# A first layer whose high and low weights are one 320-column operand, added up on VectorE

## Chip, cores, metric

One core of one Trainium2 chip. The metric is the device time of one execution in microseconds (us).

## What is computed

Four residual updates of `x` (2 x 256 rows of 512): quantised attention to a context, a mixture of low-rank experts, an attention to the same context, and a dense layer with low-rank updates. The change lies in the second, the mixture:

```python
h = xf @ gw1.T + gb1                       # 512 rows, 32 hidden
h = relu(layernorm(h) * ln_gamma + ln_beta)
gates = h @ gw2.T + gb2                    # 8 experts
top_v, top_i = top_k(gates, 2)
top_g = softmax(top_v)
allowed = counts(top_i) <= capacity
w = sum of top_g of the allowed choices, per expert
main = xf @ weight.T
tmp = xf @ lora_A                          # 8 experts x rank 16
lora = (tmp * w) @ lora_B / R
x = x + main + lora
```

`xf` is the layer norm of the rows after the first update.

## The kernel before

The kernel is one straight program per engine; the order on each engine is written out by hand, and semaphores join the engines. The 512 rows are four tiles `t` of 128. Every float32 operand of a matmul is split into a high part in the format that TensorE takes and a low part, the rest; a product is then three matmuls, high x high, high x low, low x high (the helper `three`). Tensors with `_h` and `_l` are these parts. ScalarE makes the high parts, VectorE or POOL the low ones.

Names that the rest needs:

- `base(t)`, `x1(t)` (L775, L782, VectorE): the first update. `base` needs the column sums of the context (`column_sums`, L1072), `x1` the integer matmuls (`quantised`, L1080).
- `turn(ln, t)` (L1092): four transposes of a row tile `y` into a PSUM bank. `yT_evac` (L529, ScalarE) writes `yT_h` from it, `rows_low` (L802, VectorE) `yT_l`.
- `first_layer(t)` (L1096 on): `yT` of a tile times `la`, the 32 columns of `gw1` and 128 of `lora_A` side by side (LA = 160). For each of the four 128-row pieces one matmul with `la_h` and one with `la_l` (L1106, L1107), then four with `yT_l` and `la_h` (L1110), all added into the same 160 columns of PSUM. Two tiles share a bank (`LA_BANK`, `la_cols`).
- `router_in(t)` (VectorE, L856 to L860): from the 32 hidden columns in PSUM, scaled by the row scale `nrs` (`row_scale`, L798) and with the bias, into `hraw`; then the statistics of the layer norm, whose variance goes to `ve`. POOL takes the inverse root of all four at once (L332, `inverse_root(4 * NT, NT)`), VectorE makes `hb` (L874), PE transposes it (L1256), ScalarE makes `hr`, PE the gates (L1260), VectorE the top two and `onehot`, PE the counts (L1266), VectorE the weights and `tmpw`, `tmp` times the weights (L902).
- `tmp_evac(t)` (L534, ScalarE): copies the 128 other columns to `tmp`.
- `main(t, ks)`: for each piece k of `ks` the three matmuls of `weight` into bank t; 16 pieces in all. `turn_experts(i)` (L1156) transposes `tmpw`, `lora(t)` (L1129 to L1132) adds the experts to bank t, and `x2(t)` (L915) adds bank t to the rows.
- `fold(m)` (L1145): four times six matmuls that multiply out the low-rank part of the last layer; `fold_evac` copies them on ScalarE. `queries` (L1177 to L1183) follows.
- Row tile 0 of the next layer norm: `row_bias(LN3, 0)` (L792, VectorE), `rows(LN3, 0)` (L498, ScalarE), `turn(LN3, 0)`.
- Queues behind POOL's root: `add_bias_rows(3)`, the low parts of `eb` and `lb`, which `fold` and `lora` wait for. SP holds the load of `bias` back until the last `first_layer`.

PE's order around the change:

```python
main(0, range(2, KT)); main(1, range(2, KT)); main(3, range(1)); main(2, range(1))
pe.wait_ge(S["hn_ready"], 1)
main(2, range(1, 2))
pe.wait_ge(S["hr_ready"], 1)
main(2, range(2, KT))
pe.wait_ge(S["onehot"], 1)
```

Of the kernel before, what the change touches and what calls it, by code (L numbers as in the profile page):

```python
# [88 lines left out]
def two_blocks(nc, x_d, ctx_d, ctxT_d, wq_d, wk_d, wT_d, la_d, lb_d, w1T_d, a_d, b_d, bias_d, vecs_d, out_d):  # L89
    es = ExitStack()  # L90
    with es:
# [71 lines left out]
        tmp = sb("tmp", [P, NT, ER])  # L163
# [27 lines left out]
        hb = sb("hb", [P, NT, HID])  # L191
# [16 lines left out]
        def V(name, rows=slice(0, P)):  # L208
# [7 lines left out]
            hb_ready hn_ready onehot gmax_ready tmpw_ready x2_ready weff_sum q_lo nbias p_lo x3_ready out_ready  # L216
# [49 lines left out]
        def la_cols(t):  # L266
            return bank[LA_BANK[t // 2]][:, t % 2 * SEQ:t % 2 * SEQ + LA]

# [43 lines left out]
        def _(pool):  # L312
# [107 lines left out]
            inverse_root(4 * NT, NT)  # L420
# [38 lines left out]
        def _(act):  # L459
# [151 lines left out]
            tmp_evac(0)  # L611
            tmp_evac(1)
# [74 lines left out]
        def _(dve):  # L687
# [156 lines left out]
            res_statistics(LN2, 2, "x1_ready")  # L844
            rows_low(LN2, 3)
# [6 lines left out]
            def router_in(t):  # L852

                dve.wait_ge(S["la_done"], t // 2 * 2 + 2)
                dve.wait_ge(S["nrs_ready"], t + 1)
                stt(hraw[:, t, :], la_cols(t)[:, 0:HID], nrs[:, t:t + 1], V("gb1"), ALU.mult, ALU.add).then_inc(S["hb_ready"], 1)  # L856
                dve.wait_ge(S["hb_ready"], t + 1)
                own.then(nc.vector.bn_stats(hst[:, t, :], hraw[:, t, :]))
                own.then(nc.vector.bn_aggr(hmv[:, t, :], hst[:, t, :]))
                ts(ve[:, 4 * NT + t:4 * NT + t + 1], hmv[:, t, 1:2], EPS, None, ALU.add).then_inc(S["var_ready"], 1)  # L860

            router_in(0)
# [37 lines left out]
            for t in range(NT):  # L900
                dve.wait_ge(S["tmp_sb"], t + 1)
                tt(tmpw[:, t, :].rearrange("p (e r) -> p e r", r=RANK), tmp[:, t, :].rearrange("p (e r) -> p e r", r=RANK),  # L902
                   wne[:, t, :].unsqueeze(2).to_broadcast([P, EXPERTS, RANK]), ALU.mult).then_inc(S["tmpw_ready"], 1)
# [104 lines left out]
        def _(pe):  # L1008
# [87 lines left out]
            def first_layer(t):  # L1096
                if t == 0:
                    pe.wait_ge(S["la_hi"], 1)
                    pe.wait_ge(S["la_lo"], 1)
                    pe.wait_ge(S["base_ready"], TPB)  # L1100
                if t == 2:
                    pe.wait_ge(S["base_ready"], NT)
                to = la_cols(t)
                pe.wait_ge(S["yT_hi"], t + 1)
                for k in range(KT):
                    mm(to, yT_h[:, k, t, :], la_h[:, k, :], start=k == 0, stop=False)  # L1106
                    mm(to, yT_h[:, k, t, :], la_l[:, k, :], start=False, stop=False)  # L1107
# [153 lines left out]
            main(2, range(2, KT))  # L1261
# [106 lines left out]
```

## Time and profile before

| | us |
|---|---|
| median of 3 runs | 111.72 (111.53 to 112.85) |
| the profiled execution, its own time | 111.71 |
| its span, first to last instruction | 109.9 |

The span is what the rows below divide up; the rest of the time lies around it. All start times are us from the span's start. PE is TensorE's matmul, DVE VectorE, ACT ScalarE, POOL GpSimd. A matmul's row lasts longer than it holds the engine, since matmuls are pipelined: the spacing of the starts is what one costs in a stream.

### The profile page before, as it was taken

The numbers are of one execution on the slowest core, as the hardware profiler recorded it, in microseconds if no ns is written. First come the engines' busy times: TensorE is split into PE (matmuls) and PEld (weight loads), VectorE is DVE, ScalarE is ACT, GpSimd is POOL, SyncE is SP. The second block draws the span as 40 slices with busy tenths as digits, with TensorE's granted clock in tenths as the row PEclk, the third lists the DMA queues.
The fourth block names the chain that finished last, engine by engine and source line by source line (L and its number), as shares of the span: only waits on it lengthen the run. The fifth ranks groups of instructions, "written<-read, shape, count | busy, mean of one in ns | idle before, by whom it ended". The sixth has DMA issues, their size and how long they took to land.

```text
span 109.9 us, 1783 instructions
## 1 busy us (share of the span) xinstructions
PE 104.6 (95%) x607; PEld 85.7 (78%) x609; DVE 72.1 (66%) x214; ACT 66.0 (60%) x125; POOL 77.0 (70%) x78
## 2 busy tenths in 40 slices
PE   5999799999899999999999999999999999999990
PEld 5987575589368886778779999987887888888890
DVE  0379999999897983939954091029366884785441
ACT  4442984999977595391778698259973342543200
POOL 4199434996993659996996999999999646246000
PEclk9999999999999999999999999999999999999999
DMA  2989999999500002820000000000000000001152
GB/s 72 269 293 327 420 417 413 408 420 385 244 12 0 6 0 45 320 116 0 0 0 9 0 0 3 0 0 0 6 0 0 0 0 0 0 0 40 61 191 95
DMA packets 4185, 12.57 MB, mean 114 GB/s; under 512 B 592, under 2 KB 848, under 8 KB 3664
## 3 DMA queue, kind: packets, MB, share of 16 engines
q1 hardware_dynamic: 4176, 12.45, 30.2%
q8 instruction: 5, 0.08, 0.3%
q14 instruction: 4, 0.03, 0.1%
HBM read 11.40 MB, written 1.05 MB: 113 GB/s over the span
## 4 chain that ended last, share of the span: by engine, by line
PE 77%; DVE 7%; DMA 6%; SPq 3%; ACT 2%; issue 1%; POOL 1%; DVEq 0%
PE bank L1015 13%; PE bank L1017 13%; PE bank L1016 13%; DMA wk<-in_wk 6%; PE bank L1092 6%; PE bank L1034 5%; PE bank L1145 5%; PE bank L1177 4%; PE bank L1183 3%; PE bank L1178 3%; PE bank L1202 2%; PE bank L1080 2%; PE bank L1072 1%; SPq L272 1%; DVE bank L856 1%
## 5 line engine op out<-in xcount | busy, mean ns | idle before, releaser
L332 POOL TENSOR_TENSOR rstd<-ve,mhalf 128x1 f32<-128x1 f32 (+2 forms) x12 | 8.8, 737 | 14.6 <-DVE ve L736 12.1
L802 DVE TENSOR_TENSOR yT_l<-bank,yT_h 128x512 fp32r<-128x512 f32 x12 | 8.2, 690 | 9.5 <-ACT yT_h L529 9.5
L529 ACT CAST yT_h<-bank 128x512 fp32r<-128x512 f32 x12 | 6.9, 587 | 7.2 <-PE bank L1092 7.2
L356 POOL TENSOR_TENSOR cT_l<-cT,cT_h 128x512 fp32r<-128x512 f32 x8 | 10.3, 1305 | 0.0
L356 POOL TENSOR_TENSOR ctx_l<-ctx,ctx_h 128x512 fp32r<-128x512 f32 x8 | 10.1, 1304 | 0.0
L498 ACT ACTIVATE y<-res,nb,rstd 128x512 f32<-128x512 f32 x8 | 6.4, 816 | 4.7 <-DVE nb L792 4.7
L722 DVE BATCH_NORM_STATS2 st<-res 128x6 f32<-128x512 f32 x12 | 8.2, 687 | 0.1
L1177 PE MATMUL bank<-yT_h,m_h 128*128 128x256 f32 x32 | 8.1, 286 | 0.0
L1178 PE MATMUL bank<-yT_h,m_l 128*128 128x256 f32 x32 | 8.0, 283 | 0.0
L1092 PEld LDWEIGHTS bank<-ident,y 128*128 128x128 f32 x48 | 5.5, 140 | 2.7 <-ACT y L504 1.6
L1092 PE MATMUL bank<-ident,y 128*128 128x128 f32 x48 | 7.3, 278 | 0.2
L1015 PE MATMUL bank<-weff_h,yT_h 128*128 128x512 f32 (+1 forms) x20 | 7.2, 361 | 0.0
L1015 PE MATMUL bank<-wT_h,yT_h 128*128 128x512 f32 x16 | 7.0, 438 | 0.0
L1017 PE MATMUL bank<-weff_h,yT_l 128*128 128x512 f32 (+1 forms) x20 | 7.0, 349 | 0.0
L1016 PE MATMUL bank<-weff_l,yT_h 128*128 128x512 f32 (+1 forms) x20 | 7.0, 348 | 0.0
L1015 PE MATMUL bank<-ctx_h,p_h 128*128 128x512 f32 x16 | 6.6, 414 | 0.0
L351 POOL TENSOR_SCALAR cq<-cu 128x1024 bf16<-128x1024 uint8 x4 | 4.2, 1045 | 3.5 <-ACT cu L475 2.8
L1015 PE MATMUL bank<-cT_h,q_h 128*128 128x512 f32 x16 | 6.5, 403 | 0.0
L695 DVE TENSOR_TENSOR wq_l<-wq,wq_h 128x512 fp32r<-128x512 f32 x4 | 2.8, 712 | 5.3 <-ACT wq_h L462 5.3
L1017 PE MATMUL bank<-wT_h,yT_l 128*128 128x512 f32 x16 | 6.3, 394 | 0.0
L1017 PE MATMUL bank<-ctx_h,p_l 128*128 128x512 f32 x16 | 6.3, 394 | 0.0
L1177 PEld LDWEIGHTS bank<-yT_h,m_h 128*128 128x128 f32 x32 | 6.1, 191 | 0.2 <-issue 0.2
(187 smaller groups left out, 339.4 us busy)
## 6 DMA issues: line engine op xcount, KB each, us to landing
ctx<-in_ctx SPq DMA_DIRECT2D x4, 512.0 KB, 9.2
cT<-in_ctxT SPq DMA_DIRECT2D x2, 1024.0 KB, 6.2
wq<-in_wq SPq DMA_DIRECT2D x4, 256.0 KB, 5.2
wk<-in_wk SPq DMA_DIRECT2D x4, 256.0 KB, 5.7
x<-in_x SPq DMA_DIRECT2D x2, 512.0 KB, 7.5
wT<-in_wT SPq DMA_DIRECT2D x1, 1024.0 KB, 14.1
w1T<-in_w1T SPq DMA_DIRECT2D x1, 1024.0 KB, 17.5
out<-res SPq DMA_DIRECT2D x3, 256.0 KB, 2.0
```

What stands on the lines that cost most here:

```text
L332: nc.gpsimd.tensor_tensor(rstd[:, i:i + n], ve[:, i:i + n], mhalf[:, 0:n], ALU.pow)\
L356: nc.gpsimd.tensor_tensor(lo, raw, hi.bitcast(F32), ALU.subtract).then_inc(S[lo_sem], 1)
L498: nc.scalar.activation(y[t][:], res[:, t, :], ACT.Identity, bias=nb[:, NB[ln] + t:NB[ln] + t + 1], scale=rstd[:, ln + t:ln + t + 1]).then_ ...
L529: nc.scalar.copy(yT_h[:, :, t, :], ln_bank(ln, t)[:].rearrange("p (k t) -> p k t", k=KT))\
L722: made[i] = own.mark(nc.vector.bn_stats(st[:, i, :], row))
L802: tt(yT_l[:, :, t, :], ln_bank(ln, t)[:].rearrange("p (k t) -> p k t", k=KT), yT_h[:, :, t, :].bitcast(F32), ALU.subtract).then_inc(S["yT_ ...
L1015: mm(out, sh, mh, start=first and i == 0, stop=False)
L1016: mm(out, sh, ml, start=False, stop=False)
L1017: ins = mm(out, sl, mh, start=False, stop=last and i == n - 1)
L1092: ins = nc.tensor.transpose(to[:, k * P:(k + 1) * P], y[t][:, k * P:(k + 1) * P], ident[:])
L1177: mm(to, m_h[:, k, cols], high[:, k, :], start=k == 0, stop=False)
L1178: mm(to, m_l[:, k, cols], high[:, k, :], start=False, stop=False)
```

## The change

`la_h` and `la_l` lie side by side in `la_both`, and one matmul takes both as a moving operand of 320 columns; its products lie in two halves of 160 columns in PSUM, one bank per tile. `router_in` first adds the two halves with a TENSOR_REDUCE on VectorE into `la_sum`, from which the hidden columns and, later, `tmpw` are read; ScalarE's four copies to `tmp` go. `router_in(0)` moves ahead of `rows_low(LN2, 3)`. On PE, a step of `main` moves ahead of the transpose of `hb`, the other steps between the router's matmuls are dealt out anew, and five matmuls of `fold(0)` stand among the transposes of the experts; `turn(LN3, 1)` stands ahead of all of `fold(3)`. On ScalarE `rows(LN3, 0)` goes ahead of `fold_evac(0)`.

```diff
-        la = sb("la", [P, KT, LA])
-        la_l = sb("la_l", [P, KT, LA], F32R, place["la"])
-        la_h = sb("la_h", [P, KT, LA], F32R)
+        la_both = sb("la_both", [P, 2, KT, LA], F32R)
+        la = sb("la", [P, KT, LA], F32, place["la_both"])
+        la_l, la_h = la_both[:, 0], la_both[:, 1]
...
-        tmp = sb("tmp", [P, NT, ER])
+        la_sum = sb("la_sum", [P, NT, LA])
...
-        OUT_BANK = (5, 4, 5, 4)
+        OUT_BANK = (5, 4, 0, 4)
...
-        LA_BANK = (6, 7)
-        HN_BANK, GATE_BANK, COUNT_BANK = 4, 5, 6
+        LA_BANK = (6, 5, 7, 4)
+        HN_BANK, GATE_BANK, COUNT_BANK = 6, 5, 6
...
-        def la_cols(t):
-            return bank[LA_BANK[t // 2]][:, t % 2 * SEQ:t % 2 * SEQ + LA]
+        def la_parts(t):
+            return bank[LA_BANK[t]][:, 0:2 * LA].rearrange("p (h c) -> p h c", h=2)
...
-            inverse_root(4 * NT, NT)
+            pool.wait_ge(S["hvar_ready"], NT)
+            nc.gpsimd.tensor_tensor(rstd[:, 4 * NT:5 * NT], ve[:, 4 * NT:5 * NT], mhalf[:], ALU.pow)\
+                .then_inc(S["rstd_ready"], 1)
...
-            def tmp_evac(t):
-                act.wait_ge(S["hb_ready"], t // 2 * 2 + 2)
-                nc.scalar.copy(tmp[:, t, :], la_cols(t)[:, HID:LA]).then_inc(S["tmp_sb"], 1)
...
+            rows(LN3, 0)
             fold_evac(0)
-            rows(LN3, 0)
...
+            def router_in(t):
+
+                dve.wait_ge(S["la_done"], t + 1)
+                nc.vector.tensor_reduce(la_sum[:, t, :], la_parts(t).rearrange("p h c -> p c h"), AX, ALU.add).then_inc(S["tmp_sb"], 1)
+                dve.wait_ge(S["nrs_ready"], t + 1)
+                dve.wait_ge(S["tmp_sb"], t + 1)
+                stt(hraw[:, t, :], la_sum[:, t, 0:HID], nrs[:, t:t + 1], V("gb1"), ALU.mult, ALU.add).then_inc(S["hb_ready"], 1)
...
+            row_scale(0)
+            row_scale(1)
+            router_in(0)
             rows_low(LN2, 3)
...
-            row_scale(0)
-            row_scale(1)
             row_sums()
...
-            router_in(0)
             router_in(1)
...
                 for k in range(KT):
-                    mm(to, yT_h[:, k, t, :], la_h[:, k, :], start=k == 0, stop=False)
-                    mm(to, yT_h[:, k, t, :], la_l[:, k, :], start=False, stop=False)
+                    mm(to, yT_h[:, k, t, :], la_both[:, :, k, :], start=k == 0, stop=False)
                 pe.wait_ge(S["yT_lo"], t + 1)
                 for k in range(KT):
-                    ins = mm(to, yT_l[:, k, t, :], la_h[:, k, :], start=False, stop=k == KT - 1)
+                    ins = mm(to[:, 1, :], yT_l[:, k, t, :], la_h[:, k, :], start=False, stop=k == KT - 1)
...
+            main(1, range(1))
+            turn(LN2, 2)
             main(0, range(1))
-            turn(LN2, 2)
-            main(1, range(1))
...
-            main(2, range(1))
+            main(2, range(2))
             pe.wait_ge(S["hn_ready"], 1)
...
-            main(2, range(1, 2))
+            main(2, range(2, KT))
...
-            main(2, range(2, KT))
+            main(3, range(1, KT))
...
-            fold(3, range(2))
             turn(LN3, 1)
-            fold(3, range(2, 6))
+            fold(3)
```

New waits of PE: `quantised(2)` on `m_lo`, `first_layer(1)` on `yT_lo` of tile 0, `first_layer(3)` and `main(0, ...)` on `x1_ready`, `main(1, ...)` on `wT_lo`; they name the readers of the banks that are used anew.

Three places show what moves. On PE, the first layers of tiles 2 and 3 before, from the transposes of row tile 3 on; bank 7 holds both:

```order
L1092 MATMUL bank3<-ident_126,y3_103 128x128 x4
L1106 MATMUL bank7<-la_h_73,yT_h_118 128x160
L1107 MATMUL bank7<-la_l_72,yT_h_118 128x160
...
L1110 MATMUL bank7<-la_h_73,yT_l_119 128x160 x4
L1106 MATMUL bank7<-la_h_73,yT_h_118 128x160
```

and now:

```order
L1089 MATMUL bank3<-ident_125,y3_102 128x128 x4
L1107 MATMUL bank7<-la_both_71,yT_h_117 128x320 x4
L1110 MATMUL bank7<-la_both_71,yT_l_118 128x160 x4
L1107 MATMUL bank4<-la_both_71,yT_h_117 128x320 x4
L1110 MATMUL bank4<-la_both_71,yT_l_118 128x160 x4
L1010 MATMUL bank1<-wT_h_66,yT_h_117 128x512
```

Eight short matmuls with `yT_h` have become four long ones, and tile 3 has a bank of its own.

On VectorE, from the low part of `yT` of tile 2 (first row) to the first `router_in`, before:

```order
L802 TENSOR_TENSOR yT_l<-bank,yT_h 128x4x128
L722 BN_STATS st<-res 128x6
L802 TENSOR_TENSOR yT_l<-bank,yT_h 128x4x128
L722 BN_STATS st<-res 128x6
L728 BN_AGGR mv<-st 128x2 x2
L736 TENSOR_SCALAR ve<-mv 128x1 x2
L798 TENSOR_SCALAR nrs<-rstd 128x1 x2
L770 TENSOR_SCALAR sa<-aqsum,con 128x4
L856 SCALAR_TENSOR_TENSOR bank<-bank,nrs,vecs 128x32
```

and now:

```order
L796 TENSOR_TENSOR yT_l<-bank,yT_h 128x4x128
L716 BN_STATS st<-res 128x6
L792 TENSOR_SCALAR nrs<-rstd 128x1 x2
L842 TENSOR_REDUCE la_sum<-bank 128x160
L845 SCALAR_TENSOR_TENSOR bank<-la_sum,nrs,vecs 128x32
L847 BN_STATS hst<-bank 128x6
L848 BN_AGGR hmv<-hst 128x2
L849 TENSOR_SCALAR ve<-hmv 128x1
L796 TENSOR_TENSOR yT_l<-bank,yT_h 128x4x128
L716 BN_STATS st<-res 128x6
L722 BN_AGGR mv<-st 128x2 x2
```

The row scales and `router_in(0)`, with its TENSOR_REDUCE, stand ahead of the low part of tile 3 (the second L796 row; the second L802 row before).

On PE from the counts to the transposes of `tmpw` (`wT` rows are `main`, `eb` rows `fold`, the `ones` rows the query bias), before:

```order
L1266 MATMUL bank6<-oh_154,ones_b_128 128x16 x4
L1015 MATMUL bank3<-wT_h_66,yT_h_118 128x512
L1016 MATMUL bank3<-wT_l_65,yT_h_118 128x512
L1017 MATMUL bank3<-wT_h_66,yT_l_119 128x512
L1045 MATMUL bank4<-ones_127,vq_132 128x1 x4
L1046 MATMUL bank4<-bdot_158,ones_127 128x1
L1156 MATMUL bank6<-ident_126,tmpw_122 128x128 x2
L1015 MATMUL bank3<-wT_h_66,yT_h_118 128x512
L1016 MATMUL bank3<-wT_l_65,yT_h_118 128x512
L1017 MATMUL bank3<-wT_h_66,yT_l_119 128x512
L1156 MATMUL bank4<-ident_126,tmpw_122 128x128 x2
```

and now:

```order
L1268 MATMUL bank6<-oh_153,ones_b_127 128x16 x4
L1040 MATMUL bank4<-ones_126,vq_131 128x1 x4
L1041 MATMUL bank4<-bdot_157,ones_126 128x1
L1147 MATMUL bank7<-eb_h_88,ea_h_87 128x512
L1147 MATMUL bank7<-eb_l_78,ea_h_87 128x512
L1158 MATMUL bank6<-ident_125,tmpw_121 128x128 x2
L1147 MATMUL bank7<-eb_h_88,ea_l_76 128x512
L1147 MATMUL bank7<-eb_h_88,ea_h_87 128x512
L1158 MATMUL bank4<-ident_125,tmpw_121 128x128 x2
L1147 MATMUL bank7<-eb_l_78,ea_h_87 128x512
L1131 MATMUL bank0<-lb_h_115,tmpT_h_122 128x512
```

No step of `main` is left behind the counts; matmuls of `fold(0)` stand in their place, and the first `lora` row comes two rows behind the transposes.

## Rows read from the trace of the kernel before

**Rows 1.** Page, part 1: busy us (share of the span), instructions, of each engine.

```profile
PE 104.6 (95%) x607; PEld 85.7 (78%) x609; DVE 72.1 (66%) x214; ACT 66.0 (60%) x125; POOL 77.0 (70%) x78
```

**Rows 2.** Chain that ended last, 40 to 42 us: start, us, what.

```profile
40.41 1.03 POOL rstd L332
...
41.46 0.30 DVE hb L874
...
41.81 0.33 PE bank L1256
```

**Rows 3.** Timeline of PE, 25 to 27 us: start, us, line, operands, [idle before].

```profile
25.74 0.27 PE L1106 MATMUL bank<-la_h,yT_h 128*128 128x160 f32 x1
...
26.64 0.61 PE L1110 MATMUL bank<-la_h,yT_l 128*128 128x160 f32 x4
...
27.09 0.62 PE L1064 MATMUL bank<-ident_b,aq 128*128 128x128 bf16 x8
```

**Rows 4.** Timeline of PE, 48 to 60 us: `lora`, `fold`, `turn`, `queries`.

```profile
48.38 0.40 PE L1129 MATMUL bank<-lb_h,tmpT_h 128*128 128x512 f32 x1
...
51.15 0.39 PE L1145 MATMUL bank<-eb_h,ea_h 128*128 128x512 f32 x1
...
54.06 0.66 PE L1092 MATMUL bank<-ident,y 128*128 128x128 f32 x4
...
57.78 0.30 PE L1177 MATMUL bank<-yT_h,m_h 128*128 128x256 f32 x1
...
59.72 1.12 PE L1183 MATMUL bank<-yT_l,m_h 128*128 128x256 f32 x8
```

**Rows 5.** Timeline of DVE, 28 to 41 us.

```profile
28.61 0.75 DVE L775 SCALAR_TENSOR_TENSOR res<-bank,con,x 128x512 f32<-128x512 f32 x1 [0.41 <-PE bank L1072]
...
33.45 0.69 DVE L722 BATCH_NORM_STATS2 st<-res 128x6 f32<-128x512 f32 x1
...
34.80 0.69 DVE L802 TENSOR_TENSOR yT_l<-bank,yT_h 128x512 fp32r<-128x512 f32 x1 [0.66 <-ACT yT_h L529]
...
35.41 0.68 DVE L722 BATCH_NORM_STATS2 st<-res 128x6 f32<-128x512 f32 x1
...
36.41 0.21 DVE L798 TENSOR_SCALAR nrs<-rstd 128x1 f32<-128x1 f32 x2
...
36.72 0.25 DVE L856 SCALAR_TENSOR_TENSOR bank<-bank,nrs,vecs 128x32 f32<-128x32 f32 x1
...
37.53 0.26 DVE L856 SCALAR_TENSOR_TENSOR bank<-bank,nrs,vecs 128x32 f32<-128x32 f32 x1
...
40.17 0.16 DVE L860 TENSOR_SCALAR ve<-hmv 128x1 f32<-128x1 f32 x1
```

**Rows 6.** Groups of DVE by line and form: count, busy us, mean ns.

```profile
L926 DVE TENSOR_REDUCE sm<-bank 128x1 f32<-128x512 f32 x4 | 2.7, 681 | 0.0
...
L899 DVE TENSOR_REDUCE bank<-bank 128x32 f32<-128x64 f32 x1 | 0.2, 232 | 0.0
```

**Rows 7.** Timeline of PE, 41 to 45 us: `main`, gate, counts.

```profile
41.24 0.39 PE L1017 MATMUL bank<-wT_h,yT_l 128*128 128x512 f32 x1
...
42.68 0.41 PE L1260 MATMUL bank<-vecs,hr 128*128 128x32 f32 x2
...
44.17 0.40 PE L1017 MATMUL bank<-wT_h,yT_l 128*128 128x512 f32 x1
...
44.59 0.26 PE L1266 MATMUL bank<-oh,ones_b 128*128 128x16 bf16 x4
```

**Rows 8.** Timeline of POOL, 45 us: `lb_l`, the low part of `lb`.

```profile
45.12 1.27 POOL L356 TENSOR_TENSOR lb_l<-lb,lb_h 128x512 fp32r<-128x512 f32 x1
```

**Rows 9.** Timeline of DVE, 51.8 us: `row_bias(LN3, 0)`.

```profile
51.84 0.21 DVE L792 TENSOR_SCALAR nb<-mv,rstd 128x1 f32<-128x1 f32 x1
```

**Rows 10.** Timeline of ACT, 53 us: `rows(LN3, 0)`.

```profile
53.19 0.82 ACT L498 ACTIVATE y<-res,nb,rstd 128x512 f32<-128x512 f32 x1
```

More of the change, by code:

```diff
@@ L190, in two_blocks @@
         aqsum = sb("aqsum", [P, NT])
-        hb = sb("hb", [P, NT, HID])
+        hb = sb("hb", [P, NT, HID], F32, place["y2"])
         hst = sb("hst", [P, NT, 6])
@@ L844, in _ @@
             res_statistics(LN2, 2, "x1_ready")
+            def router_in(t):
[4 more added lines that the diff above has]
+                stt(hraw[:, t, :], la_sum[:, t, 0:HID], nrs[:, t:t + 1], V("gb1"), ALU.mult, ALU.add).then_inc(S["hb_ready"], 1)
+                dve.wait_ge(S["hb_ready"], t + 1)
+                own.then(nc.vector.bn_stats(hst[:, t, :], hraw[:, t, :]))
+                own.then(nc.vector.bn_aggr(hmv[:, t, :], hst[:, t, :]))
+                ts(ve[:, 4 * NT + t:4 * NT + t + 1], hmv[:, t, 1:2], EPS, None, ALU.add).then_inc(S["hvar_ready"], 1)
+            row_scale(0)
+            row_scale(1)
+            router_in(0)
             rows_low(LN2, 3)
@@ L847, in _ @@
             moments((LN2 + 2, LN2 + 3))
-            row_scale(0)
-            row_scale(1)
             row_sums()
[L852 to L860, printed above, removed]
-            router_in(0)
             router_in(1)
@@ L901, in _ @@
                 dve.wait_ge(S["tmp_sb"], t + 1)
[L902 removed]
+                tt(tmpw[:, t, :].rearrange("p (e r) -> p e r", r=RANK), la_sum[:, t, HID:LA].rearrange("p (e r) -> p e r", r=RANK),
                    wne[:, t, :].unsqueeze(2).to_broadcast([P, EXPERTS, RANK]), ALU.mult).then_inc(S["tmpw_ready"], 1)
@@ L1078, in quantised @@
                 pe.wait_ge(S["cq_ready"], 2 * b + 2)
+                if t == 2:
+                    pe.wait_ge(S["m_lo"], 1)
                 for k in range(KT):
@@ L1100, in first_layer @@
                     pe.wait_ge(S["base_ready"], TPB)
+                if t == 1:
+                    pe.wait_ge(S["yT_lo"], 1)
                 if t == 2:
                     pe.wait_ge(S["base_ready"], NT)
-                to = la_cols(t)
+                if t == 3:
+                    pe.wait_ge(S["x1_ready"], NT)
+                to = la_parts(t)
                 pe.wait_ge(S["yT_hi"], t + 1)
                 for k in range(KT):
-                    mm(to, yT_h[:, k, t, :], la_h[:, k, :], start=k == 0, stop=False)
-                    mm(to, yT_h[:, k, t, :], la_l[:, k, :], start=False, stop=False)
+                    mm(to, yT_h[:, k, t, :], la_both[:, :, k, :], start=k == 0, stop=False)
                 pe.wait_ge(S["yT_lo"], t + 1)
                 for k in range(KT):
-                    ins = mm(to, yT_l[:, k, t, :], la_h[:, k, :], start=False, stop=k == KT - 1)
+                    ins = mm(to[:, 1, :], yT_l[:, k, t, :], la_h[:, k, :], start=False, stop=k == KT - 1)
                 ins.then_inc(S["la_done"], 1)
@@ L1116, in main @@
                     pe.wait_ge(S["m_lo"], t + 1)
+                    if t == 0:
+                        pe.wait_ge(S["x1_ready"], 3)
                 for k in ks:
-                    if t == 0:
+                    if t < 2:
                         pe.wait_ge(S["wT_lo"], k + 1)
@@ L1268, in _ @@
             ins.then_inc(S["cnt_done"], 1)
-            main(3, range(1, 2))
             query_bias()
+            fold(0, range(2))
             turn_experts(0)
-            main(3, range(2, 3))
+            fold(0, range(2, 4))
             turn_experts(1)
-            main(3, range(3, KT))
+            fold(0, range(4, 5))
             for t in range(NT):
                 lora(t)
-            fold(0)
+            fold(0, range(5, 6))
             fold(1)
```

20 lines of the change are left out of this document (8 added, 12 removed).

## The prediction

> **What bounds the kernel now.** The page's first part comes first: TensorE's matmuls are busy for 95% of the span [rows 1], so at first sight a kernel with less matmul work is a shorter kernel. That share is an average, though, and the chain that ended last shows where it is not the whole truth: between 40 and 42 us the chain leaves PE and runs POOL `rstd`, DVE `hb`, PE transpose [rows 2]; POOL's 40.41 follows VectorE's last variance of 40.17 [rows 5]. This is the router: its four normalised tiles are made on VectorE, and PE has to wait for them before the one transpose of L1256. The timeline of PE shows the wait: the last `main` matmul ahead of it starts at 41.24 [rows 7], a 512-column matmul holds PE for 0.23, and the transpose starts at 41.81 [rows 2], so PE stands for 0.34. The timeline of VectorE [rows 5] is therefore the one to read from 28 to 41 us, and the change works in just that stretch.
>
> **The matmuls of the first layer.** Spacing, not the duration in a row, is the price of a pipelined matmul. Eight 160-column matmuls take from 25.74 to 26.64 [rows 3], 0.1125 each. Sixteen of 256 columns take from 57.78 to 59.72, 0.121 each, and the twelve 512-column ones of `lora` from 48.38 to 51.15, 0.231 each [rows 4]. A 320-column form is not in the trace. Its bounds are the 160-column spacing (0.1125) and the 512-column one (0.231); I take the straight line from 256 to 512, 0.121 + 64/256 x 0.110 = 0.149. A tile now has four of these in place of eight short ones, 0.59 for 0.90; its four low products stay. That is 0.31 less per tile, 1.2 us of PE in all (bounds: 1.8 to none).
>
> The rows say that a 160-column matmul costs nearly what a 256-column one does, so something other than its columns sets the pace. The Trainium skill (TensorE: Matmul & The Clock Gate, "Back-to-back issue gap") gives columns/2.4 + 2.5 ns for a warm matmul; by that two of 160 cost 138 ns, one of 320 costs 136, and the merge saves nothing. The same page's "LDWEIGHTS" gives 107 ns for a load of 128 columns, which is what the 112 ns of the row agrees with; by it the merge saves the load. The case without a saving is a rival below.
>
> **How much of it is passed on at first.** Tiles 0 and 1 free PE 0.62 us before `turn_quantised(2)`, which started at 27.09 [rows 3]. VectorE's `base(2)` waited 0.41 for the column sums that follow, and started at 28.61 [rows 5]. So VectorE is free at 28.20, and from there to the x1 statistics of tile 2 everything comes 0.41 earlier, no more: -0.41. The rest of the 0.62 becomes idle time of PE before `turn(LN2, 2)`.
>
> **What VectorE gets.** Each `router_in` gains one TENSOR_REDUCE that reads 320 PSUM elements and writes 160 sums, and everything after it in `router_in` waits for it. Nearest rows: 512 elements 0.681, 64 elements 0.232 [rows 6]. These two are the bounds; on the line between them 320 elements cost 0.49, plus 0.04 until the next dependent instruction starts (L856 lasts 0.25 to 0.26; a `router_in` is 0.81 from one start at 36.72 to the next at 37.53 [rows 5]). I take 0.53, so a `router_in` of 1.34, because both bounds are of the same operation on the same memory. That its bias instruction now reads SBUF instead of PSUM I take as nothing: 512-column operations last 0.69 from PSUM (34.80) and 0.69 from SBUF (35.41) [rows 5]. The Trainium skill (VectorE: DVE Perf Modes, "The TRN2 errata — SBUF-src ops pay a fixed extra latency per instruction") has 58 cycles from SBUF and 120 from PSUM ahead of the elements; by that, as an estimate, each would be 0.065 us cheaper and the sum 0.26 less. The rows here don't show it, and they decide.
>
> `router_in(0)` also moves ahead of `rows_low(LN2, 3)`, into a gap in which VectorE waited 0.66 for `yT_h` [rows 5]. It does not fit. The statistics of 33.45 now start at 33.04, an operation of 512 columns gives way to the next after 0.61 (34.80 to 35.41), the two scales take 0.13 (0.21 for the pair at 36.41, less the overlap of 0.08), and `router_in(0)` 1.34: `rows_low(LN2, 3)` starts at 33.04 + 0.61 + 0.13 + 1.34 = 35.12, not 34.80: +0.32.
>
> From there to the transpose it was 41.81 - 34.80 = 7.01. Out of this go the moved `router_in` (0.81) and scales (0.13), and three reduces come in (1.59): 7.66. The transpose starts at 42.78, **0.97 later than before**.
>
> What does PE do meanwhile? `first_layer(3)` stands until the low part is written (35.12 + 0.69 + 0.04 = 35.85) and ends at 36.30, where before `main` started at 36.62 [rows 7]. Seven `main` steps took from 36.62 to 41.47, 0.69 each; now there are eight, to 41.84. So PE waits 0.94 where it waited 0.34, and 1.2 us of saved matmuls are gone at this point.
>
> **After the transpose.** Before, 6.57 us led from the transpose to `lora` (48.38 [rows 4]). One `main` step fewer is left in it: -0.69. The counts came 1.91 after the gate (42.68 to 44.59) although the last `main` matmul was off PE at 44.17 + 0.23 = 44.40 [rows 7], so 0.19 was waiting for `onehot`. Three steps now stand between the two, PE arrives 2.4 after the gate, and that wait goes: -0.19. Five matmuls of `fold(0)` come ahead of `lora`: 5 x 0.231 = +1.15. `lora` starts at 42.78 + 6.84 = 49.62, 1.24 later, with 1.15 of later work done. Net +0.09.
>
> `x2` and the statistics follow `lora`, so the bias of row tile 0, done at 51.84 + 0.21 [rows 9], comes at 53.29. ScalarE then needs 0.82 for `y` [rows 10], now ahead of the fold's copy: 54.11, and the transpose of `turn(LN3, 0)` at about 54.13, against 54.06 [rows 4]; PE itself gets there at 49.62 + 19 x 0.231 = 54.01. Twelve fold matmuls and a `turn` follow as before. From `queries` on nothing is changed.
>
> **Edits that I cost at nothing.** The four copies of `tmp` leave ScalarE, which is not on the path in that stretch. POOL's router root waits 0.95 longer, and behind it stand the low parts of `eb` and `lb`: `lb_l` ran from 45.12 for 1.27 [rows 8], so both end near 47.4, ahead of `lora` at 49.62; `eb_l`, ready where `lb_l` starts (46.1), is ahead of the first fold at about 48 (49.62 less 1.15 and two transposes). Without that cover the delay would reach `lora` directly. `x1_ready`, `m_lo` and `yT_lo` as new waits of PE name work that ends well before. No DMA is issued elsewhere; SP's bias load still follows the last first layer.
>
> **The sum.** The profiled execution took 111.71 for a span of 109.9, and the median is 111.72, so they agree. The transpose: +0.32 (with the -0.41 in it) and +0.65 (7.66 - 7.01) are +0.97. From there to `lora`: -0.69 - 0.19 + 1.15 = +0.27, so +1.24. Less the 1.15 of fold work already done: +0.09. At the `turn`: +0.07. 111.71 + 0.07 is 111.8 us: no change that can be measured, as about 2% (2.2 us) is what a measurement of this kernel can tell from none.
>
> **Rivals.** (a) PE decides. If the reduce is so short that the transpose is ready when PE arrives at 41.84, 0.94 is saved: 110.9. It needs four times 0.24 less, a reduce of 0.29 with its wait. For it: 64 elements take 0.232. Against it: 512 take 0.681 [rows 6].
> (b) Slower, by the reduce. All four stand on the way to the transpose, so each 0.01 more costs 0.04. At the price of 512 elements (0.68 + 0.04, if 160 written sums weigh like elements) they cost 0.76 more: 112.6. The kernel is slower than before from a reduce with wait of 0.51 on. For it: pairs of 160 apart are a pattern that no row has.
> (c) The change doesn't save what it says: 320 columns in two runs of 160 pace like two matmuls. Then `base(2)` isn't earlier and the 0.41 is lost: 112.2. Against it: the pace of 256 columns, 0.121 [rows 4]. This is the case of the skill's gap formula.
>
> **Chances.** Forecast 0.60, (a) 0.17, (b) 0.13, (c) 0.06, another 0.04. The forecast's own range is 111.4 to 112.2 (a reduce 0.08 shorter or 0.1 longer). With (a) at its lower end and (b) at its upper one the range is 110.9 to 112.6. Faster by over 2% needs 109.5, below (a): 0.02. Slower by over 2% needs 113.9, above (b): 0.03. Within: 0.95.
>
> **What would show it.** Right: the 320-column matmuls some 0.15 apart; four reduces near 0.49 on VectorE; `base(2)` near 28.2; an idle PE of nearly 1 us, put down to `hb`, ahead of the `hb` transpose at 42.8; no wait before the counts; `queries` near 57.9. Wrong: a transpose near 41.9 with no wait (then (a)), one past 43.2 (then (b)), 0.22 between the long matmuls (then (c)), or a new stall after `lora`.

## The result and the profile after

| | us |
|---|---|
| before, median of 20 runs | 111.88 (111.45 to 113.14) |
| after, median of 20 runs | 112.37 (111.86 to 113.88) |
| ratio after to before | 1.0054, 95% interval 1.0035 to 1.0074 |

So the change costs 0.6 us (0.0054 x 111.9). That is inside the whole range of 110.9 to 112.6, but above the forecast's own: 111.71 x 1.0054 is 112.3, where the forecast ended at 112.2 and rival (b) went on to 112.6. The interval of the ratio leaves out "no change" (1.0000) and the forecast's 1.0008.

The page's first part, after, beside [rows 1]: less matmul work in a longer span, and PE a smaller share of it.

```profile
PE 104.4 (93%) x593; PEld 85.0 (76%) x593; DVE 73.5 (66%) x218; ACT 65.1 (58%) x121; POOL 77.8 (69%) x78
```

PE's waits from 24 to 62 us (line, releaser: us in total, times, longest). The announced one for `hb` is there; the wait for `yT_l` is the one of `first_layer(3)`.

```profile
PE bank L1258 <- DVE hb L869: 1.1, 1, 1.1
PE bank L1110 <- DVE yT_l L796: 0.5, 1, 0.5
PE bank L1077 <- ACT aqT L493: 0.2, 1, 0.2
```

The ratio is of the fast executions alone, and the profiled one of after, 113.88, is a slow one. It came to `base(2)` 1.4 us later than forecast (in the ten other kernels with the merge it starts between 27.82 and 29.45), so I count times from the start of `base(2)`: 28.20 in the forecast, 29.60 in the trace. VectorE's timeline, after, beside [rows 5]:

```profile
29.60 0.74 DVE L769 SCALAR_TENSOR_TENSOR res<-bank,con,x 128x512 f32<-128x512 f32 x1
...
35.14 0.48 DVE L842 TENSOR_REDUCE la_sum<-bank 128x160 f32<-128x320 f32 x1
35.73 0.26 DVE L845 SCALAR_TENSOR_TENSOR bank<-la_sum,nrs,vecs 128x32 f32<-128x32 f32 x1
...
36.54 0.68 DVE L796 TENSOR_TENSOR yT_l<-bank,yT_h 128x512 fp32r<-128x512 f32 x1
...
38.92 0.26 DVE L845 SCALAR_TENSOR_TENSOR bank<-la_sum,nrs,vecs 128x32 f32<-128x32 f32 x1
...
39.73 0.20 DVE L792 TENSOR_SCALAR nrs<-rstd 128x1 f32<-128x1 f32 x2
39.85 0.48 DVE L842 TENSOR_REDUCE la_sum<-bank 128x160 f32<-128x320 f32 x1
40.44 0.61 DVE L845 SCALAR_TENSOR_TENSOR bank<-la_sum,nrs,vecs 128x32 f32<-128x32 f32 x1
...
41.61 0.48 DVE L842 TENSOR_REDUCE la_sum<-bank 128x160 f32<-128x320 f32 x1
...
43.28 0.68 DVE L866 TENSOR_TENSOR ea_l<-ea,ea_h 128x512 fp32r<-128x512 f32 x1
```

Three things are to be seen. The reduces take 0.48, as forecast. The bias instruction behind each (L845) starts 0.11 after the reduce's end, not 0.04 (35.14 + 0.48 = 35.62 to 35.73), so a `router_in` is 1.40 (35.14 to 36.54). And the third bias instruction takes 0.61 where the others take 0.26, so that `router_in` is 1.76 (39.85 to 41.61). POOL's timeline shows what ran beside it, from 40.32 to 41.01:

```profile
38.31 0.71 POOL L332 TENSOR_TENSOR rstd<-ve,mhalf 128x2 f32<-128x2 f32 x1 [2.75 <-DVE ve L730]
39.00 1.33 POOL L356 TENSOR_TENSOR ea_l<-ea,ea_h 128x512 fp32r<-128x512 f32 x1
40.32 0.69 POOL L340 TENSOR_SCALAR prod<-wk,vecs 128x512 f32<-128x512 f32 x1
43.18 1.02 POOL L421 TENSOR_TENSOR rstd<-ve,mhalf 128x4 f32<-128x4 f32 x1 [2.17 <-DVE ve L849]
```

PE's timeline, after, for the places of [rows 3], [rows 4] and [rows 7]:

```profile
25.89 0.84 PE L1107 MATMUL bank<-la_both,yT_h 128*128 128x320 f32 x4
26.57 0.57 PE L1110 MATMUL bank<-la_both,yT_l 128*128 128x160 f32 x4
26.98 0.79 PE L1107 MATMUL bank<-la_both,yT_h 128*128 128x320 f32 x4
27.61 0.61 PE L1110 MATMUL bank<-la_both,yT_l 128*128 128x160 f32 x4
...
37.27 0.68 PE L1110 MATMUL bank<-la_both,yT_l 128*128 128x160 f32 x4 [0.53 <-DVE yT_l L796]
37.79 0.43 PE L1010 MATMUL bank<-wT_h,yT_h 128*128 128x512 f32 x1
...
43.08 0.39 PE L1012 MATMUL bank<-wT_h,yT_l 128*128 128x512 f32 x1
44.58 0.33 PE L1258 MATMUL bank<-ident,hb 128*128 128x128 f32 x1 [1.11 <-DVE hb L869]
...
51.48 0.46 PE L1131 MATMUL bank<-lb_h,tmpT_h 128*128 128x512 f32 x1
51.78 0.39 PE L1132 MATMUL bank<-lb_l,tmpT_h 128*128 128x512 f32 x1
...
56.13 0.66 PE L1089 MATMUL bank<-ident,y 128*128 128x128 f32 x4
...
59.91 0.28 PE L1179 MATMUL bank<-yT_h,m_h 128*128 128x256 f32 x1
```

| from `base(2)` to | forecast | after | |
|---|---|---|---|
| `rows_low(LN2, 3)` | 6.92 | 6.94 | +0.02 |
| transpose of `hb` | 14.58 | 14.98 | +0.40 |
| `lora` | 21.42 | 21.88 | +0.46 |
| `turn(LN3, 0)` | 25.93 | 26.53 | +0.60 |
| `queries` | 29.65 | 30.31 | +0.66 |

Most of the difference is made before the transpose, on VectorE. From `rows_low` to the transpose the forecast had 7.66 and the trace has 8.04: two `router_in` of 1.40 and one of 1.76 for three of 1.34 are +0.54, and 0.13 comes back because the reduce, unlike the old bias instruction, does not wait for the row scales (39.73 to 39.85, where it was 0.25).

### The profile page after: what moved, and what is told of

It is laid out like the page before. It is cut to its first block, busy times and chain, and to the rows that moved or that the text cites. A ratio compares the mean times of both kernels' runs of the same rounds, so it can differ in the third digit from the quotient of the medians.

```text
span 112.0 us, 1759 instructions
## 1 busy us (share of the span) xinstructions
PE 104.4 (93%) x593; PEld 85.0 (76%) x593; DVE 73.5 (66%) x218; ACT 65.1 (58%) x121; POOL 77.8 (69%) x78
## 4 chain that ended last, share of the span: by engine, by line
PE 60%; DVE 25%; DMA 5%; ACT 2%; POOL 2%; issue 2%; SPq 1%; DVEq 0%
PE bank L1010 11%; PE bank L1012 11%; PE bank L1011 11%; DMA wq<-in_wq 5%; PE bank L1089 4%; DVE st L716 4%; PE bank L1147 4%; PE bank L1185 3%; PE bank L1179 3%; PE bank L1180 3%; DVE yT_l L796 2%; PE bank L1029 2%; DVE aq L748 2%; PE bank L1204 2%; PE bank L1077 2%
## 5 line engine op out<-in xcount | busy, mean ns | idle before, releaser
L332 POOL TENSOR_TENSOR rstd<-ve,mhalf 128x1 f32<-128x1 f32 (+1 forms) x11 | 8.4, 763 | 13.5 <-DVE ve L730 11.1
L796 DVE TENSOR_TENSOR yT_l<-bank,yT_h 128x512 fp32r<-128x512 f32 x12 | 8.2, 688 | 7.8 <-ACT yT_h L531 7.7
L1012 PE MATMUL bank<-cT_h,q_l 128*128 128x512 f32 x16 | 6.3, 392 | 0.0
```

The costliest lines, as they stand in the source:

```text
L332: nc.gpsimd.tensor_tensor(rstd[:, i:i + n], ve[:, i:i + n], mhalf[:, 0:n], ALU.pow)\
L796: tt(yT_l[:, :, t, :], ln_bank(ln, t)[:].rearrange("p (k t) -> p k t", k=KT), yT_h[:, :, t, :].bitcast(F32), ALU.subtract).then_inc(S["yT_ ...
L1012: ins = mm(out, sl, mh, start=False, stop=last and i == n - 1)
```

## Experiments

Theory V: VectorE's chain to the transpose of `hb` sets the time, and the rest of the change is worth something. Rival P: the new order on PE, or the new banks and their waits, cost the time. Then theories on the two sizes that were off. Ratios are to the kernel before.

**The new order alone.** The kernel before with the new order on PE from the transpose of `hb` to `turn(LN3, 1)`, and `rows(LN3, 0)` ahead of `fold_evac(0)`; two separate operands, no reduce.

```diff
-            main(2, range(1))
+            main(2, range(2))
             pe.wait_ge(S["hn_ready"], 1)
...
-            fold_evac(0)
             rows(LN3, 0)
+            fold_evac(0)
```

> The kernel before with only the new order from the transpose of hb on: main(2, range(2)) ahead of it, main(2), main(3) and fold(0) dealt out as in the change, fold(3) behind turn(LN3, 1), rows(LN3, 0) ahead of fold_evac(0). First layer, router and banks as before. Theory V: hb is ready at 41.8 as before, PE arrives at 36.62 + 8 x 0.69 = 42.2 and doesn't wait; one step fewer and no wait for onehot afterwards: 0.5 below the kernel before, 111.4, ratio 0.9956. Rival P: the new order costs what the change lost, ratio 1.003 or more.

Measured: 0.9943 (0.9915 to 0.9971). VectorE's wait ahead of `base(2)` and PE's transpose, which no longer waits:

```profile
29.36 0.75 DVE L775 SCALAR_TENSOR_TENSOR res<-bank,con,x 128x512 f32<-128x512 f32 x1 [0.47 <-PE bank L1072]
...
42.90 0.27 PE L1256 MATMUL bank<-ident,hb 128*128 128x128 f32 x1
```

The order is a gain by itself, 0.6 us, so P falls as far as the order goes; the new banks are tried with the split reduce below. Without the merge `base(2)` waits for the column sums, as in [rows 5]; after, it does not.

**The change without the new order.** The same edit the other way round, on the changed kernel.

> The changed kernel with the order of before on PE from the transpose of `hb` to `turn(LN3, 1)`, and on ScalarE `fold_evac(0)` ahead of `rows(LN3, 0)` again: the merged operand, the reduce and the early `router_in(0)` alone. Theory V (VectorE's chain to the transpose sets the time, and the new order on PE fills the wait that it leaves): one step of `main` less stands ahead of the transpose, PE waits 1.1 + 0.69 = 1.8 for `hb`, and the order's gain of 0.6% is lost: ratio 1.011. Rival P (the new order brings nothing here, since PE is late anyway): 1.005.

Measured: 1.0124 (1.0065 to 1.0182). PE's wait, and the stretches from 44 to 50 us (length, busy PE, PEld, DVE, ACT, POOL, granted clock, DMA share, GB/s). The granted clock is TensorE's; 1.00 is its upper level of 2.4 GHz and 0.50 its lower one of 1.2:

```profile
PE bank L1258 <- DVE hb L869: 1.8, 1, 1.8
```

```profile
44.00:46.00 2.00, 2.00 (x9) 1.44 (x8) 1.14 (x14) 1.68 (x7) 2.00 (x3) 0.76 0.27 57
46.00:48.00 2.00, 2.00 (x9) 1.31 (x8) 1.26 (x7) 0.58 (x2) 2.00 (x2) 0.50 0.99 377
48.00:50.00 2.00, 2.00 (x15) 1.81 (x14) 1.11 (x5) 0.30 (x2) 1.29 (x2) 0.89 0.57 225
```

PE stood for 1.8, and ran at the lower clock level for a while behind it. The direction is V's; how much of the 0.7% over the changed kernel is the order and how much that clock is not separated here. Of its six executions, three at a mean granted clock of 0.985 took 114.32 to 114.69; the others, at 0.998 to 1.000, took 112.88, 113.36 and 115.00.

**The reduce twice.** Each reduce of the changed kernel is done two times over.

```diff
+                own.then(nc.vector.tensor_reduce(la_sum[:, t, :], la_parts(t).rearrange("p h c -> p c h"), AX, ALU.add))
                 nc.vector.tensor_reduce(la_sum[:, t, :], la_parts(t).rearrange("p h c -> p c h"), AX, ALU.add).then_inc(S["tmp_sb"], 1)
```

> The changed kernel with every TENSOR_REDUCE of router_in made twice in a row (the second waits for the first). Nothing is left out. Theory V: the chain to hb grows by 4 x (0.48 + 0.04) = 2.1, all of it on the path, so 2.1 above the changed kernel: 114.5, ratio to before 1.023. Rival P (the reduces stand mostly beside PE's work): 0.5 or less above it, ratio under 1.01.

Measured: 1.0323 (1.0255 to 1.0391). The direction is V's, the size is above it. PE waited 3.0 for `hb`, and the granted clock fell behind that wait:

```profile
46.00:48.00 2.00, 2.00 (x6) 1.52 (x6) 0.00 (x0) 1.07 (x2) 2.00 (x3) 0.50 0.34 66
```

The one execution whose mean granted clock stayed at 0.998 took 114.95, 1.026 of the kernel before, which is near V's 1.023; those at 0.985 took 116.12 to 116.79.

**`router_in(0)` back in its place.** The scales and `router_in(0)` stand behind the low part of tile 3 and its statistics again.

```diff
-            row_scale(0)
-            row_scale(1)
-            router_in(0)
             rows_low(LN2, 3)
...
+            row_scale(0)
+            row_scale(1)
             row_sums()
+            router_in(0)
             router_in(1)
```

> The changed kernel with the row scales and router_in(0) back behind rows_low(LN2, 3) and its statistics, as the order was before. Theory V: rows_low(LN2, 3) comes 0.75 earlier and PE's wait of 0.5 in first_layer(3) goes, but the whole router_in(0) of 1.4 then stands behind it, so hb is 0.65 to 0.8 later and the time 0.65 to 0.8 above the changed kernel, ratio 1.012. Rival P: PE gains its 0.5 in first_layer(3) and keeps it, ratio 1.001.

Measured: 1.0293 (1.0253 to 1.0332). The early `router_in(0)` is a gain, but taking it back costs 2.7 us over the changed kernel (0.0239 x 112) where 0.65 to 0.8 were expected. The first bias instruction on VectorE, POOL beside it, and PE's first matmuls behind the transpose:

```profile
38.13 1.30 DVE L845 SCALAR_TENSOR_TENSOR bank<-la_sum,nrs,vecs 128x32 f32<-128x32 f32 x1
```

```profile
38.08 1.30 POOL L356 TENSOR_TENSOR ea_l<-ea,ea_h 128x512 fp32r<-128x512 f32 x1
```

```profile
45.87 0.33 PE L1258 MATMUL bank<-ident,hb 128*128 128x128 f32 x1 [3.33 <-DVE hb L869]
...
47.19 0.63 PE L1011 MATMUL bank<-wT_l,yT_h 128*128 128x512 f32 x1
47.62 0.63 PE L1012 MATMUL bank<-wT_h,yT_l 128*128 128x512 f32 x1
```

An instruction of 32 columns took 1.30 and ended at 39.43, just behind POOL's `ea_l` at 39.38. Behind the longer wait the 512-column matmuls are 0.43 apart instead of 0.23. Theory L: a VectorE instruction with two operands from SBUF that starts while POOL works stands until POOL's instruction has ended.

**The same, with POOL out of the way.** POOL's `ea_l` and `prod` ahead of the root of the row statistics.

```diff
+            low("ea_hi", 1, "ea_lo", ea_l[:, 0, :], ea[:, 0, :], ea_h[:, 0, :])
+            bias_rows(3)
             inverse_root(LN2 + TPB, TPB)
-            low("ea_hi", 1, "ea_lo", ea_l[:, 0, :], ea[:, 0, :], ea_h[:, 0, :])
-            bias_rows(3)
```

> The kernel with the late `router_in(0)`, in which PE waited 3.3 for `hb` where 2.4 were expected, with POOL's `ea_l` and `prod` moved ahead of POOL's root of the row statistics, where POOL was idle for 2.0. Theory L: the first bias instruction, which stood for 1.30 until POOL's `ea_l` ended, takes 0.26, so PE waits 3.3 - 1.0 = 2.3; ratio 1.0293 - 0.0093 = 1.020 if TensorE's granted clock still falls behind the wait, 1.013 if it stays at 1. Rival: the long bias instruction had nothing to do with POOL; it stays, and the ratio at 1.029.

Measured: 1.0083 (1.0047 to 1.0119). The first bias instruction, and PE's transpose with its wait:

```profile
36.72 0.26 DVE L845 SCALAR_TENSOR_TENSOR bank<-la_sum,nrs,vecs 128x32 f32<-128x32 f32 x1
```

```profile
43.40 0.33 PE L1258 MATMUL bank<-ident,hb 128*128 128x128 f32 x1 [2.29 <-DVE hb L869]
```

L holds: the bias instruction is 1.04 shorter, and so is PE's wait (3.33 to 2.29). The time is below both numbers given: 2.1% of 112, 2.35 us, are saved for 1.0 of wait. From 40 to 52 us the granted clock stays at 1.00 in this execution, so I put the other 1.3 down to the clock of the late form, whose executions all have a mean granted clock of 0.970 to 0.985. No run sets the clock by itself, so this is argued. The twelve executions of the kernel here point the same way: three at 0.983 to 0.985 took 114.27 to 115.09, and seven at 0.997 to 1.000 took 112.39 to 112.78, while two fit neither group (113.10 at 0.949, 114.03 at 0.998).

**`prod` behind the router's root** in the changed kernel, the third bias instruction's neighbour.

```diff
-            bias_rows(3)
             pool.wait_ge(S["hvar_ready"], NT)
...
+            bias_rows(3)
             add_bias_rows(3)
```

> The changed kernel with one POOL instruction moved: `prod` (the 512-column product that ran from 40.32 to 41.01, over the third bias instruction of `router_in`) comes behind the router's root. In the kernel before, that bias instruction reads one operand from PSUM and one from SBUF and took 0.26 beside the same `prod`; in the changed one it reads two from SBUF and took 0.61. Theory L (an instruction of VectorE with two SBUF operands that starts while POOL works stands until POOL's instruction ends): the third bias instruction is back at 0.26, the wait of PE for `hb` falls from 1.1 by 0.35, ratio to before 1.0054 - 0.0031 = 1.002. Rival: the long instruction has another cause, it stays at 0.61 and the ratio at 1.005. If POOL's queue behind the root now decides (`lb_l` 0.69 later), PE waits ahead of `lora` and the ratio is above 1.006.

Measured: 1.0046 (1.0013 to 1.0079). By the trace L holds; the third bias instruction and PE's wait:

```profile
39.58 0.26 DVE L845 SCALAR_TENSOR_TENSOR bank<-la_sum,nrs,vecs 128x32 f32<-128x32 f32 x1
```

```profile
PE bank L1258 <- DVE hb L869: 0.8, 1, 0.8
```

PE does not wait ahead of `lora`, so POOL's queue behind the root does not decide. The ratio by itself does not tell 1.002 from 1.005; the comparison of both repairs below does more.

**The wait for the row scale ahead of the reduce** in the changed kernel, so that one wait is left between the reduce and the bias instruction.

```diff
                 dve.wait_ge(S["la_done"], t + 1)
+                dve.wait_ge(S["nrs_ready"], t + 1)
                 nc.vector.tensor_reduce(la_sum[:, t, :], ...
-                dve.wait_ge(S["nrs_ready"], t + 1)
                 dve.wait_ge(S["tmp_sb"], t + 1)
```

> The changed kernel with the wait for the row scale moved ahead of the reduce. From the end of the reduce to the start of the bias instruction it was 0.11, and I had forecast 0.04, the step from one dependent instruction to the next in the kernel before. Two waits stand between the two. Theory W (the second wait costs the 0.07): the gap is 0.04, each `router_in` 0.07 shorter, 0.28 in all, ratio to before 1.0054 - 0.0025 = 1.003, or 0.3% less still if the third bias instruction then starts ahead of POOL's `prod`. Rival R (it is the way from the reduce's write to the read): the gap stays at 0.11 and the ratio at 1.005.

Measured: 1.0033 (1.0002 to 1.0064). VectorE:

```profile
33.76 0.49 DVE L843 TENSOR_REDUCE la_sum<-bank 128x160 f32<-128x320 f32 x1
34.29 0.26 DVE L845 SCALAR_TENSOR_TENSOR bank<-la_sum,nrs,vecs 128x32 f32<-128x32 f32 x1
...
35.10 0.68 DVE L796 TENSOR_TENSOR yT_l<-bank,yT_h 128x512 fp32r<-128x512 f32 x1
...
38.94 0.64 DVE L845 SCALAR_TENSOR_TENSOR bank<-la_sum,nrs,vecs 128x32 f32<-128x32 f32 x1
```

The gap is 0.04 and the `router_in` 1.34 (33.76 to 35.10), the forecast's number: W holds for the gap. Little of it reaches PE, because the third bias instruction starts earlier but still ends with POOL's `prod` (it takes 0.64). The ratio's interval holds 1.005 too, so W rests on the trace.

**Both repairs.** The last two edits together.

> The changed kernel with both repairs at once: `prod` behind the router's root, and the wait for the row scale ahead of the reduce. The two costs that the forecast did not have are gone: all bias instructions take 0.26 and start 0.04 behind the reduce. Theory V (these two are all that the forecast's chain lacked): `hb` comes 0.35 + 0.2 earlier than in the changed kernel, PE waits some 0.6 for it, and the ratio to before is 1.000, within 0.002 (the forecast was 111.8 to 111.71, 1.0008). Rival: another term of the sum is off as well, and the ratio stays at 1.003 or above.

Measured: 1.0011 (0.9979 to 1.0044). The transpose with PE's wait, and `lora`:

```profile
43.38 0.33 PE L1258 MATMUL bank<-ident,hb 128*128 128x128 f32 x1 [0.65 <-DVE hb L869]
...
50.29 0.46 PE L1131 MATMUL bank<-lb_h,tmpT_h 128*128 128x512 f32 x1
```

From `base(2)` (28.90 in this trace) that is 14.48 and 21.39, against a forecast of 14.58 and 21.42; `queries`, at 58.69, are at 29.79 against 29.65. With the two costs gone the kernel takes the time that was forecast, to 0.14 in this trace; the interval of the ratio alone does not rule out the rival's 1.003.

**The reduce split.** On the chain only the 32 hidden columns are added up; the 128 others wait for VectorE's idle time ahead of `hb` and behind it.

```diff
-                nc.vector.tensor_reduce(la_sum[:, t, :], ...
+                nc.vector.tensor_reduce(la_sum[:, t, 0:HID], la_parts(t)[:, :, 0:HID].rearrange("p h c -> p c h"), AX, ALU.add).then_inc(S["hsum_ready"], 1)
...
+            experts_in(0)
-            dve.wait_ge(S["ea_hi"], 2)
-            tt(ea_l[:, 1, :], ...
...
                 .then_inc(S["hn_ready"], 1)
+            experts_in(1)
+            experts_in(2)
+            experts_in(3)
+            dve.wait_ge(S["ea_hi"], 2)
+            tt(ea_l[:, 1, :], ...
```

> The changed kernel with each TENSOR_REDUCE cut in two: the 32 hidden columns (64 elements) ahead of the router's bias as now, the 128 columns of the experts later, beside the transposes, gates and main steps that VectorE waits for (1.95 us between hb and g). Nothing is left out. Theory V (the time goes with VectorE's chain to the transpose of hb): a reduce on the chain falls from 0.48 to 0.23, the chain is 4 x 0.25 = 1.0 shorter, PE's wait before that transpose falls from 1.1 to some 0.2, and the time is 0.9 to 1.0 below the changed kernel: 111.4, ratio to before 0.996. Rival P (the loss comes from PE's new order and the banks behind it): the wait falls, but the time stays at 1.005.

Measured: 0.9947 (0.9920 to 0.9973). VectorE:

```profile
34.13 0.21 DVE L842 TENSOR_REDUCE la_sum<-bank 128x32 f32<-128x64 f32 x1
34.45 0.26 DVE L845 SCALAR_TENSOR_TENSOR bank<-la_sum,nrs,vecs 128x32 f32<-128x32 f32 x1
...
38.63 0.43 DVE L845 SCALAR_TENSOR_TENSOR bank<-la_sum,nrs,vecs 128x32 f32<-128x32 f32 x1
```

With the reduce short on the chain, the same matmuls, banks and order are faster than before: V holds on the chain, and P falls for the banks too. But 0.9947 is no better than the 0.9943 of the new order without the merge, so up to here the gain is the order's, and that the merge itself is worth something is not shown.

**Two bias instructions instead of the reduce,** both reading PSUM, the rest as in the split form.

```diff
-                nc.vector.tensor_reduce(la_sum[:, t, 0:HID], ...
-                stt(hraw[:, t, :], la_sum[:, t, 0:HID], nrs[:, t:t + 1], V("gb1"), ALU.mult, ALU.add)...
+                stt(la_sum[:, t, 0:HID], la_parts(t)[:, 0, 0:HID], nrs[:, t:t + 1], V("gb1"), ALU.mult, ALU.add)...
+                stt(hraw[:, t, :], la_parts(t)[:, 1, 0:HID], nrs[:, t:t + 1], la_sum[:, t, 0:HID], ALU.mult, ALU.add)...
```

> The split form with the addition of the 32 hidden columns in two bias instructions instead of a reduce and one: the first takes the first half from PSUM times the row scale plus the bias into SBUF, the second the other half from PSUM times the row scale plus that. A second instruction of 0.26 and 0.04 until the next starts makes a `router_in` of 0.81 + 0.30 = 1.11, against 1.13 with the reduce of 32 columns, and neither reads two operands from SBUF, so none should stand for POOL (the third bias instruction was 0.43 in the split form). Theory V with L: the transpose comes some 0.2 earlier than in the split form, where PE waited 0.2 for `hb` and 0.3 for `yT_l`: ratio to before 0.993, against 0.9947 of the split form, and no bias instruction above 0.27. Rival: PE is no longer late there at all, so nothing more is to be had: 0.995.

Measured: 0.9923 (0.9894 to 0.9953). VectorE's third pair, which ran beside POOL's `ea_l` and `prod` (37.88 to 39.85):

```profile
38.56 0.25 DVE L843 SCALAR_TENSOR_TENSOR la_sum<-bank,nrs,vecs 128x32 f32<-128x32 f32 x1
38.85 0.26 DVE L845 SCALAR_TENSOR_TENSOR bank<-bank,nrs,la_sum 128x32 f32<-128x32 f32 x1
```

None of the eight is above 0.26, as V with L has it. The transpose of `hb` comes at 42.34, 13.68 behind `base(2)`; with the new order alone it was 14.01 from where VectorE was free for `base(2)` (29.36 less 0.47, to 42.90). At `lora` (49.48 and 49.74) nothing of this is left, 20.82 against 20.85. In between VectorE's `ea_l`, which the split form puts behind `hb` and ahead of the reading of the gates, met POOL's `eb_l` (43.17 to 46.17), and PE stood 0.17 for `onehot` ahead of the counts:

```profile
43.20 1.82 DVE L877 TENSOR_TENSOR ea_l<-ea,ea_h 128x512 fp32r<-128x512 f32 x1
```

**PE's last waits filled,** in the form with two bias instructions. One step of `main` between the first layers of tiles 2 and 3, one more ahead of the transpose, and `ea_l` ahead of `hb`, where it takes 0.68.

```diff
             first_layer(2)
-            first_layer(3)
             main(1, range(1, 2))
+            first_layer(3)
...
-            main(2, range(2))
+            main(2, range(3))
             pe.wait_ge(S["hn_ready"], 1)
```

> The form with two bias instructions from PSUM, with PE's one wait filled: a step of `main` stands between the first layers of tiles 2 and 3, where PE waited 0.36 for `yT_l` of tile 3, one step more of `main` stands ahead of the transpose of `hb`, and VectorE's `ea_l` (1.82 beside POOL's `eb_l`) moves into the idle time ahead of `hb`, so that the gates are read as soon as they are there. Theory V, with PE as the bound once it never waits: 0.36 less, ratio 0.9923 - 0.0032 = 0.989. Rival: the wait only moves behind the transpose of `hb` or ahead of the counts, and the ratio stays at 0.992.

Measured: 110.33 us, 0.9878 (0.9835 to 0.9920), the fastest. All of PE's waits from 24 to 62 us:

```profile
PE bank L1084 <- ACT aqT L493: 0.2, 1, 0.2
```

In the kernel with the new order alone this is PE's only wait too (0.2, of the same kind), so in both PE decides in this stretch, and the one with the merge has less for it to do: 0.9878 against 0.9943 (0.9915 to 0.9971) is 0.7 us. The intervals meet at their ends, so that is the likely worth of the merge with its short addition, not a sure one.

## Why the prediction held, and where it did not

- **What bounds the kernel.** Right: VectorE's chain to the transpose. More on the chain is later (the reduce twice, the late `router_in(0)`), less is earlier (split, two bias instructions), and the order of PE alone is a gain. It is the bound of before and after, not of the forms with a short addition, in which PE hardly waits.
- **The pace of 320 columns.** Four took 0.68 and 0.63 (25.89 to 26.57, 26.98 to 27.61), 0.16 to 0.17 each against 0.149 forecast. The merge saves 0.22 to 0.27 a tile, not 0.31. Rival (c), two paces of 0.1125, falls, and with it its reading by the Trainium skill's gap formula (TensorE: Matmul & The Clock Gate, "Back-to-back issue gap"): as an estimate that gave 0.136 for 320 columns and 0.138 for two of 160, which take 0.225 here. That section of the Trainium skill calls it the gap of an isolated matmul; these stand in a stream, each with a weight load of its own (593 on PEld for PE's 593).
- **What is passed on.** Right in kind: `base(2)` has no idle time after; without the merge it waits (0.47). That it comes "near 28.2" is not tested by any of these traces, which scatter by more than 0.41 there.
- **`router_in` of 1.34.** The term that was mis-sized: 1.40 in three of four, 1.76 in the third. The reduce was right (0.48 for 0.49). Two steps beside it were not. "Plus 0.04 until the next dependent instruction starts" was read where one wait stood between the two; here there were two, and it was 0.11. And "its bias instruction now reads SBUF instead of PSUM I take as nothing" asked only how long such an instruction takes alone. Its second operand was in SBUF already, so it became one with two SBUF operands, and beside POOL it stood 0.35 longer. In six kernels the bias instruction with two SBUF operands that began beside POOL's `ea_l` or `prod` ended 0.04 to 0.06 behind it (41.05 and 41.01 after), and it took 0.26 where POOL was idle. The Trainium skill (SBUF — State Buffer, "SBUF: two separate sides") has this rule: VectorE and GpSimd share a pair of ports, an instruction of VectorE with two inputs in SBUF needs it against a GpSimd instruction that reads SBUF, and whichever starts first keeps it for its whole instruction. The traces agree with it for POOL's 512-column instructions. They do not for POOL's inverse roots of 2 and 4 columns, whose inputs lie in SBUF too: after, the second bias instruction began inside the first one's row (38.92, POOL 38.31 to 39.02) and took 0.26, and `ea_l` took 0.68 inside the second's (43.28, POOL 43.18 to 44.20), where beside `eb_l` it took 1.82. Why these do not stop VectorE is not shown. The saving of 0.065 that another rule of the Trainium skill would have given (VectorE: DVE Perf Modes, "The TRN2 errata — SBUF-src ops pay a fixed extra latency per instruction") is not there: 0.26 from SBUF as from PSUM, with the output in PSUM both times.
- **The wait of PE and the legs behind it.** Right in kind. The forecast let the last matmul ahead of the transpose hold PE for 0.23; counted so, PE is free at 43.31 (43.08 + 0.23) and waits 1.27 for 0.94. (The profile's 1.11 starts at the end of that matmul's row, as its 0.18 did before where the prediction had 0.34.) PE comes 0.07 later than forecast, 13.71 from `base(2)` for 13.64: behind their wait the four low products of `first_layer(3)` take 0.52 (37.27 to 37.79) for 0.45. (The 36.62 that the prediction takes from [rows 7] is not among its rows; the trace of before has it, `36.62 0.43 PE L1015 MATMUL bank<-wT_h,yT_h 128*128 128x512 f32 x1`.) The legs from the transpose to `lora`, `turn(LN3, 0)` and `queries` were forecast 0.06, 0.14 and 0.06 too short. Half of the 0.14 lies at the first matmul of `lora`, 0.30 from the second (51.48 to 51.78) where it was 0.23 before; why, and where the rest comes from, stays open.
- **Rivals.** (a), PE decides, is not what happened. With a short addition on the chain PE waits 0.2 or nothing for `hb`, as (a) has it, and the time is 0.5% to 0.8% below the kernel before; but the order alone gives 0.6%. (b), a slower reduce, had the right direction and place, a `router_in` on the chain that is too long, and the time fell into its part of the range, but it did not have the right instruction: the reduce was at its forecast.

## What to carry to other kernels

Work that TensorE saves ahead of a wait is only worth something if the engine it waits for gets no more to do: put on the chain only the columns that the chain needs, and the rest where that engine is idle. When an operand moves from PSUM to SBUF, look at where the other operand is and what POOL does at that time, not only at how long the instruction takes alone. Measure the parts of a change one by one: here the order on PE alone gave what the whole form with the split reduce gave. A gap between two dependent instructions is read from rows with the same number of waits between them.

## What the runs showed of the hardware

- A VectorE instruction of 0.26 took 0.43 to 1.30 behind a 512-column POOL instruction when both its operands were in SBUF, and 0.25 to 0.26 beside the same POOL instructions with one of them in PSUM. A 512-column one with two SBUF operands took 1.82 instead of 0.68, and POOL's two beside it 3.00 instead of 2.53. Beside POOL's `rstd` of 2 or 4 columns neither was longer.
- One wait between two dependent VectorE instructions left 0.03 to 0.04 from the end of one to the start of the next, two left 0.11.
- Behind a long stand of PE the granted clock fell to 0.50, the level of 1.2 GHz: after 3.0 and 3.3 us of waiting, and in one execution after 1.8 (with 0.5 shortly before), but not after 2.3 in another kernel's. In that last kernel three of twelve executions have a mean clock of 0.983 to 0.985 and eight one of 0.997 to 1.000. So the length of the wait alone does not decide here; what else does was not tried.
